# Byte addresses of the routed experts' weights, computed one tile ahead on TensorE's sequencer

## The chip, the cores and the metric

The kernel runs on one core of a Trainium2 chip (trn2). The metric is the device time of one execution in microseconds (us); the median of several runs is compared. TensorE (PE) multiplies, VectorE (DVE), ScalarE (ACT) and GpSimd (POOL) work on elements, SyncE (SP) issues most DMAs. Each engine has a sequencer that reads its instructions one after the other; instructions on registers are carried out there.

## The reference, cut to what matters

A small vision tower: 32 images become 37 tokens each of width 192; a linear attention block, a mixture of experts (MoE), a causal attention block and a second block with routed widths follow. The change touches only the MoE block:

```python
def _expert(xf, W1, W2, W3):
    gate = jnp.minimum(xf @ W1, LIMIT)
    up = jnp.clip(xf @ W3, -LIMIT, LIMIT)
    return jax.nn.silu(gate) * up @ W2
...
_, indices = jax.lax.top_k(routed_scores, K)         # K = 2 of E = 8 experts
...
y = _expert(flat, w1s, w2s, w3s)                     # shared expert, all tokens
routed = jnp.einsum('td,te->td', out_e, combine)     # the two chosen experts, weighted
return (y + routed).reshape(B, T, D)
```

D is 192, the inner width is 768, and there are 1184 tokens.

## The kernel before, in words

**Tiles.** Tokens are handled in tiles of 128 rows. Ten tiles (`SHARED_TILES`) go through the shared expert; 26 tiles (`ROUTED_TILES`) hold the (token, expert) pairs sorted by expert, each tile of one expert alone. In the order of PE, seven shared tiles come first, then the 26 routed ones, then three shared ones.

**Weights.** Each weight is held in float16 as a high part and a low part, so that products of float16 come near float32. The first-layer weights of all eight experts lie in three arrays `w13` (L134) indexed by expert, gate or up (`m`), and column; the second-layer weights in two arrays `w2r` (L135). The shared expert has its own arrays `w13s` and `w2s`, whose addresses are constants.

**One tile on PE.** `turn_rows` (L574 on) transposes the gathered rows of the next tile by six small products (L580, L583, L584). `gate_up` calls `first_layer` four times (L592 to L603: two halves `g` of the width, gate and up `m`); each makes three blocks of 128 columns with five products each, so 60 products of 128x128 by 128 columns (L602), with the weights as the stationary operand. `down` (L610 to L620) makes the second layer of the tile in front: six blocks `f` of three products with 192 columns each, so 18 products (L619), with the weights as the moving operand. In the loop over routed tiles the order is: `turn_rows(q + 1)`, `gate_up(q, e)`, every fourth tile `word_of` (a load of the next word of expert numbers into a register, L717), then `down(q - 1, behind)`.

**The other engines in the stage.** For each tile ACT copies the transposed rows (L982), applies silu to the gate (L989), converts the hidden rows to float16 (L998) and scales the result (L1005). DVE clips the up half (L1281), multiplies (L1284) and makes the low part (L1289). POOL gathers the rows of a tile by an indirect DMA (L414) into one of four buffers, as soon as PE has turned the tile that was in it. SP stores results (L328). First-layer banks and hidden rows are doubled, and `down` of a tile waits (`M["lo"]`, L611) for rows whose first layer ended one `gate_up` earlier.

Of the kernel before, what the change touches and what calls it, by code (L numbers as in the profile page):

```python
# [5 lines left out]
F32 = mybir.dt.float32  # L6
F16 = mybir.dt.float16
I32 = mybir.dt.int32
ALU = mybir.AluOpType
ACT = mybir.ActivationFunctionType  # L10
AX = mybir.AxisListType

P = 128
SLOT = 64
NIMG, NTOK, D, NH, HD = 32, 37, 192, 12, 16
# [12 lines left out]
FFN = 768  # L28
# [3 lines left out]
EXPERTS, TOPK = 8, 2  # L32
SHARED_TILES = -(-NIMG * NTOK // P)

ROUTED_TILES = (NIMG * NTOK * TOPK - EXPERTS) // P + EXPERTS
# [7 lines left out]
GROUP = 4  # L43
# [4 lines left out]

XSCALE, WSCALE = 16.0, 16.0

UNITS = 6

# [5 lines left out]
class Place:  # L59
# [3 lines left out]
        self.nc, self.at = nc, start  # L63

    def take(self, name, shape, dt=F32):
        size = {F32: 4, I32: 4, F16: 2}[dt]
        for n in shape[1:]:
            size *= n
        t = self.nc.alloc_sbuf_tensor_at(name, shape, dt, offset=self.at)[tuple(slice(None) for _ in shape)]
        self.at += -(-size // 32) * 32  # L70
        return t

def vit(nc, x_patches, tok_w, tok_pos, tok_onehot, tok_addrows, l0_qkv, l0_proj, ident_in, hmask17,
# [10 lines left out]
    with ExitStack() as ctx:  # L85
        def sem(name):
            return ctx.enter_context(nc.semaphore(name))
# [36 lines left out]
        wk = keep.take("wk", [P, TOPK, TILES])  # L124
        gather_at = keep.take("gather_at", [P, TOPK, TILES], I32)
        rows_at = keep.take("rows_at", [P, MTILES], I32)

        tile_experts = keep.take("tile_experts", [1, WORDS], I32)

        ex = Place(nc, keep.at)

        w13 = [ex.take(f"w13_{part}", [P, EXPERTS, 2, FFN], F16) for part in range(3)]  # L134
        w2r = [ex.take(f"w2r_{part}", [P, EXPERTS, 6, D], F16) for part in range(2)]  # L135
        routed_at = ex.at
        w13s = [ex.take(f"w13s_{part}", [P, 2, FFN], F16) for part in range(3)]
        w2s = [ex.take(f"w2s_{part}", [P, 6, D], F16) for part in range(2)]
# [84 lines left out]
        high16 = p2.take("high16", [P, PICKS], F16)  # L223
        slot_bits = p2.take("slot_bits", [P, PICKS], I32)
        p3 = Place(nc, sp1.at)
# [18 lines left out]
        pr_mm = sem("pr_mm")  # L244
        stage_in = [sem(f"stage_in{u}") for u in range(UNITS)]
        high_set = sem("high_set"); stage_free = sem("stage_free")
# [39 lines left out]
        def _(sp):  # L286
# [5 lines left out]
            def load_stage(e, u, at):  # L292
                if u < 4:
                    src, dst = moe_13[e, u], stage[at]
                else:
                    src, dst = moe_2[e, u - 4], stage[at][:, 0:3 * D]
                sp.dma_start(dst, src).then_inc(stage_in[at], 16)

            for u in range(UNITS):
                load_stage(0, u, u)  # L300
# [12 lines left out]
            for e in range(1, ALL):  # L313
                for u in range(3 if e == EXPERTS else UNITS):

                    sp.wait_ge(stage_free, UNITS * (e - 1) + u + 1)
                    load_stage(e, u, u)
# [19 lines left out]

            for u in range(3, UNITS):
                sp.wait_ge(stage_free, UNITS * EXPERTS + u - 2)
                load_stage(EXPERTS, u, u - 3)  # L340
# [41 lines left out]
        def _(pool):  # L382
# [16 lines left out]
            def root0(d, ready, done, place):  # L399

                pool.wait_ge(ready, d + 1)
                pool.tensor_tensor(place[1], place[0], neghalf, ALU.pow).then_inc(done, 1)

# [62 lines left out]
            def root(a, d, j, ready="ve", done="rs"):  # L466

                pool.wait_ge(a[ready], d + 1)
                pool.tensor_tensor(rs[j], ve[j], neghalf, ALU.pow).then_inc(a[done], 1)  # L469

# [6 lines left out]
            def attention_step(d, j, more):  # L477
# [5 lines left out]
                if d == 1:  # L483
                    pool.wait_ge(c2_in, 16 * len(fourth))
                    for c in range(2):
                        ins = pool.tensor_tensor(beta4[:, c], ranges[:, c], gb[:, c, 1:2].to_broadcast([P, 4]), ALU.mult)
                    ins.then_inc(beta4_set, 1)
                if 2 <= d < 6:
                    part = slice(2 * (d - 2), 2 * (d - 2) + 2)
                    pool.tensor_tensor(w_f2s[:, part], w_f2[:, part, 0, :], w_f2[:, part, 1, :], ALU.add).then_inc(w2_set, 1)  # L490

# [13 lines left out]
        def _(pe):  # L505
# [68 lines left out]
            def turn_rows(q):  # L574
                pe.wait_ge(xg_in[q % XGS], 16 * (q // XGS) + 16)
                if q > 0:
                    pe.wait_ge(M["xt"], q)
                src = xg[q % XGS]
                o = banks[:, 0].bitcast(F16)
                pe.transpose(o[:, 0:P], src[:, 0:P], ident16)  # L580
                for i, c0 in ((1, P), (3, D + P)):
                    for half in range(2):
                        pe.transpose(o[64 * half:64 * half + 64, P * i:P * i + P], src[:, c0:c0 + 64], ident16)  # L583
                pe.transpose(o[:, 2 * P:3 * P], src[:, D:D + P], ident16).then_inc(M["xt_mm"], 1)  # L584

            def first_layer(q, e, g, m):

                b, free, done = ((1, "silu", "gate_mm"), (3, "clip", "up_mm"))[m]
                pe.wait_ge(M["xt"], q + 1)
                if q > 0:  # L590

                    pe.wait_ge(M[free], 2 * q + g - 1)  # L592
                for f in range(3):
                    o = banks[:, b + g, P * f:P * f + P]
                    c0 = P * (3 * g + f)

                    for i, (part, x) in enumerate(((0, 0), (0, 2), (1, 0), (2, 1), (2, 3))):
                        if e is None:
                            w = w13s[part][:, m, c0:c0 + P]
                        else:  # L600
                            w = w13[part][:, bass.ds(e, 1), m, c0:c0 + P].rearrange("p o f -> p (o f)")  # L601
                        mm = pe.matmul(o, w, xt16[q % 2][:, x, :], start=(i == 0), stop=(i == 4))  # L602
                mm.then_inc(M[done], 1)  # L603

            def gate_up(q, e=None):
                for g in range(2):
                    for m in range(2):
                        first_layer(q, e, g, m)

            def down(q, e=None):  # L610
                pe.wait_ge(M["lo"], 2 * q + 2)  # L611
                o = banks[:, 5 + q % 2, 0:D]
                for f in range(6):
                    for i, (hx, wx) in enumerate(((0, 0), (1, 0), (0, 1))):
                        if e is None:
                            w = w2s[wx][:, f, :]
                        else:
                            w = w2r[wx][:, bass.ds(e, 1), f, :].rearrange("p o d -> p (o d)")  # L618
                        mm = pe.matmul(o, eh[q % 2][:, hx, f, :], w, start=(f == 0 and i == 0), stop=(f == 5 and i == 2))  # L619
                mm.then_inc(M["y_mm"], 1)  # L620

# [70 lines left out]
            def rows_by_place():  # L692
# [6 lines left out]
                mm.then_inc(rows_mm, 1)  # L699

            down(0)
            for q in range(2, SHARED_FIRST):
                if q < SHARED_FIRST - 1:
                    turn_rows(q + 1)
                if q == 3:
                    places()
                gate_up(q)
                if q == SHARED_FIRST - 2:
                    rows_by_place()
                down(q - 1)  # L710
# [5 lines left out]
            def word_of(n):  # L716
                return pe.value_load(tile_experts[0:1, n:n + 1], min_val=0, max_val=WORD_MAX)  # L717

            word = word_of(0)
            behind = None  # L720
            for r in range(ROUTED_TILES):
                q = SHARED_FIRST + r
                e = (word // EXPERTS ** (r % GROUP)) % EXPERTS
                turn_rows(q + 1)
                gate_up(q, e)
                if r % GROUP == GROUP - 1 and r + 1 < ROUTED_TILES:

                    word = word_of(r // GROUP + 1)
                down(q - 1, behind)
                behind = e  # L730
            for q in range(ROUTED_END, MTILES):
                if q + 1 < MTILES:
                    turn_rows(q + 1)
                gate_up(q)
                down(q - 1, behind)
                behind = None
# [410 lines left out]
        def _(dve):  # L1147
# [13 lines left out]
            def less_mean_over_deviation(dst, src, mean, root, done):  # L1161
                for t in range(2):
                    ins = dve.tensor_scalar(dst[:, t, 0:D], src[t], mean[:, t, 0:1], root[:, t:t + 1], ALU.subtract, ALU.mult)  # L1163
                ins.then_inc(done, 1)

            def low(e, u, at, n):
# [7 lines left out]
                else:  # L1174
# [3 lines left out]
                    src = stage[at][:, 0:3 * D].rearrange("p (c d) -> p c d", c=3)  # L1178
                dve.scalar_tensor_tensor(lo, src, WSCALE, hi, ALU.mult, ALU.subtract).then_inc(stage_free, 1)

# [569 lines left out]
```

## Time and profile before

| | us |
|---|---|
| median of 3 runs | 673.93 |
| lowest and highest | 671.8, 678.29 |
| the profiled execution, its own time | 673.3 |
| its span from first to last instruction | 671.5 |
| mean granted TensorE clock | 0.976 |
| PE busy | 612.6 (91%) |
| DVE busy | 442.7 (66%) |
| ACT busy | 301.8 (45%) |

### The profile page before, as it was taken

The page shows a single profiled execution, that of the slowest core. Times are in us where ns is not written, and L with a number is a line of the kernel's source. Part 1 is how long each engine was busy: PE and PEld are TensorE (multiplying, and loading weights), DVE is VectorE, ACT ScalarE, POOL GpSimd, SP SyncE. Part 2 cuts the span into 40 slices and gives each one's busy share as a digit, 9 for nine tenths or more (in the row PEclk, how much of TensorE's full clock was granted, in tenths as well). Part 3 has the DMA queues.
Part 4 walks back from the last instruction along what each step waited for, and adds up shares of the span by engine and source line. Part 5 has one row for each costly group of instructions (what it writes and reads, how often), then busy time and mean ns, then how long its engine had stood idle before and what let it go on. Part 6 is the DMA issues. An engine that isn't in the chain of part 4 may idle for free.

```text
span 671.5 us, 16840 instructions
## 1 busy us (share of the span) xinstructions
PE 612.6 (91%) x6367; PEld 540.5 (80%) x6367; DVE 442.7 (66%) x1150; ACT 301.8 (45%) x610; POOL 115.9 (17%) x147
## 2 busy tenths in 40 slices
PE   4899999887699999999999979999879999999996
PEld 4889999777688777777787978779868898888985
DVE  0388999888966445555444658777775677776651
ACT  0134453477334444444343455455325545556443
POOL 2111110320051111111110433534010000000000
PEclk9899999898899999999999989999979999999999
DMA  8266665632012112101110271211000000000000
GB/s 302 74 210 217 210 214 189 195 117 75 10 52 68 55 37 67 37 25 34 30 35 16 54 239 39 49 24 24 2 0 2 8 8 8 1 8 9 8 8 7
DMA packets 26552, 46.44 MB, mean 69 GB/s; under 512 B 5931, under 2 KB 16815, under 8 KB 26223
## 3 DMA queue, kind: packets, MB, share of 16 engines
q1 hardware_dynamic: 21934, 32.41, 15.0%
q0 software_dynamic: 4544, 12.98, 7.6%
q8 instruction: 55, 0.90, 0.6%
q14 instruction: 19, 0.15, 0.1%
HBM read 39.35 MB, written 6.02 MB: 68 GB/s over the span
## 4 chain that ended last, share of the span: by engine, by line
PE 75%; DVE 13%; ACT 5%; issue 3%; DVEq 2%; DMA 2%; POOL 0%; SPq 0%; ACTq 0%
PE banks L602 19%; PE banks L619 7%; PE banks L893 5%; PE banks L511 4%; PE banks L517 4%; PE banks L521 4%; PE banks L522 3%; PE banks L759 3%; PE banks L760 3%; PE banks L794 3%; PE banks L748 3%; PE banks L749 2%; PE banks L866 2%; PE banks L867 2%; PE banks L783 2%
## 5 line engine op out<-in xcount | busy, mean ns | idle before, releaser
L602 PE MATMUL banks<-xt,w 128*128 128x128 f16 x1560 | 122.1, 219 | 0.4
L602 PEld LDWEIGHTS banks<-xt,w 128*128 x1560 | 97.6, 96 | 21.7 <-issue 2.8
L1281 DVE TENSOR_SCALAR upc<-banks 128x384 f32<-128x384 f32 x72 | 40.0, 556 | 83.1 <-PE banks L602 83.1
L414 POOL DMA_INDIRECT xg<-moe_rows_in,rows_at x36 | 37.0, 1027 | 173.3 <-PE banks L584 130.9
L932 ACT COPY xc<-banks 128x512 f32<-128x512 f32 x48 | 27.7, 585 | 87.1 <-PE banks L511 87.1
L998 ACT CAST eh<-h 128x384 f16<-128x384 f32 x72 | 36.4, 508 | 63.6 <-DVE h L1284 63.6
L989 ACT ACTIVATE sil<-banks 128x384 f32<-128x384 f32 x72 | 34.8, 492 | 61.7 <-PE banks L602 44.7
L469 POOL TENSOR_TENSOR rs<-ve,neghalf 128x2 f32<-128x2 f32 x24 | 18.7, 777 | 188.6 <-DVE ve L1159 188.6
L619 PE MATMUL banks<-w2r,eh 128*128 x468 | 44.2, 247 | 3.2 <-issue 3.2
L602 PE MATMUL banks<-xt,w13s 128*128 128x128 f16 x600 | 39.7, 229 | 6.3 <-DVE upc L1281 6.3
L1284 DVE SCALAR_TENSOR_TENSOR h<-sil,upc 128x384 f32<-128x384 f32 x72 | 40.2, 558 | 5.3 <-ACT sil L989 2.8
L602 PEld LDWEIGHTS banks<-xt,w13s 128*128 128x128 f16 x600 | 37.5, 103 | 7.0 <-issue 6.9
L1289 DVE TENSOR_TENSOR eh<-h,eh 128x384 f16<-128x384 f32 x72 | 39.8, 555 | 3.7
L517 PE MATMUL banks<-w_tok,patches 128*128 128x192 f32 x192 | 39.4, 363 | 2.4 <-DMA patches<-x_patches_dram 2.4
L619 PEld LDWEIGHTS banks<-w2r,eh 128*128 128x128 f16 x468 | 33.0, 97 | 10.3 <-issue 4.5
L517 PEld LDWEIGHTS banks<-w_tok,patches 128*128 128x128 f32 x192 | 35.3, 212 | 3.9 <-issue 3.1
L463 POOL DMA_INDIRECT got<-moe_rows_out,gather_at x32 | 31.1, 970 | 35.1 <-DMA moe_rows_out<-ysb 26.4
L1480 DVE TENSOR_TENSOR vx<-banks,m_v 111x408 f32<-111x408 f32 x32 | 17.1, 577 | 26.8 <-PE banks L760 26.8
L1068 ACT ACTIVATE kx<-banks,m_k 128x296 f32<-128x296 f32 x48 | 20.9, 507 | 29.3 <-PE banks L749 29.2
L893 PE MATMUL banks<-w_f2s,hid 128*128 128x192 f32 x192 | 33.3, 330 | 0.0
L1163 DVE TENSOR_SCALAR xn<-h,mv,rs 128x192 f32<-128x192 f32 (+1 forms) x64 | 22.4, 392 | 16.5 <-POOL rs L469 14.3
L893 PEld LDWEIGHTS banks<-w_f2s,hid 128*128 128x128 f32 x192 | 31.0, 190 | 0.5
(241 smaller groups left out, 1343.1 us busy)
## 6 DMA issues: line engine op xcount, KB each, us to landing
stage<-moe_dram SPq DMA_DIRECT2D x28, 384.0 KB, 3.8
patches<-x_patches_dram POOLq DMA_DIRECT2D x16, 384.0 KB, 3.6
w<-moe_dram SPq DMA_DIRECT2D x16, 288.0 KB, 4.3
moe_rows_out<-ysb SPq DMA_DIRECT2D x36, 96.0 KB, 1.6
w<-moe_dram SPq DMA_DIRECT2D x8, 384.0 KB, 4.3
moe_rows_in<-rows SPq DMA_DIRECT2D x8, 192.0 KB, 3.8
w_f<-ffn_w_dram SPq DMA_DIRECT2D x1, 1536.0 KB, 10.5
w_f<-ffn_w_dram SPq DMA_DIRECT2D x1, 1484.0 KB, 6.9
```

Source lines behind the costliest of these rows:

```text
L414: pool.indirect_dma_start(out=xg[b], out_offset=None, in_=xs[0:2 * P * duos, :], in_offset=bass.IndirectOffsetOnAxis(ap=rows_at[:, q:q + 1 ...
L463: pool.indirect_dma_start(out=got[:, k, 2 * d + i, :], out_offset=None, in_=ys[0:ROUTED_TILES * P, :], in_offset=bass.IndirectOffsetOnAxis ...
L517: mm = pe.matmul(bank(j, 0)[:, t * D:(t + 1) * D], patches[t][:, c, :], w_tok[:, c, :], start=(c == 0), stop=(c == 5))
L602: mm = pe.matmul(o, w, xt16[q % 2][:, x, :], start=(i == 0), stop=(i == 4))
L619: mm = pe.matmul(o, eh[q % 2][:, hx, f, :], w, start=(f == 0 and i == 0), stop=(f == 5 and i == 2))
L893: pe.matmul(bank(j, 3 * t)[:, 0:D], hid[j][:, c, 2 * t:2 * t + 2, :].rearrange("p i s -> p (i s)"), w_f2s[:, c, :], start=(c == 0), stop=F ...
L932: act.copy(cols[j].rearrange("p c n -> p (c n)"), bank(j, b)).then_inc(done, 1)
L989: act.activation(sil[g], banks[:, 1 + g, 0:3 * P], ACT.Silu, scale=1 / (XSCALE * WSCALE)).then_inc(M["silu"], 1)
L998: act.copy(eh[q % 2][:, 0, 3 * g:3 * g + 3, :].rearrange("p f n -> p (f n)"), h32[g]).then_inc(M["hi"], 1)
L1281: dve.tensor_scalar(upc[g], banks[:, 3 + g, 0:3 * P], LIMIT * XSCALE * WSCALE, -LIMIT * XSCALE * WSCALE, ALU.min, ALU.max).then_inc(M["cli ...
L1284: dve.scalar_tensor_tensor(h32[g], sil[g], SILU_LIMIT, upc[g], ALU.min, ALU.mult).then_inc(M["h"], 1)
L1289: dve.tensor_tensor(eh[q % 2][:, 1, 3 * g:3 * g + 3, :].rearrange("p f n -> p (f n)"), h32[g], eh[q % 2][:, 0, 3 * g:3 * g + 3, :].rearran ...
```

## The change

All routed weights lie in one array `weights` of bytes, expert after expert (13,824 bytes each), and `w13` and `w2r` are views of it. In place of the expert's number, PE's loop carries `at`, the byte offset of the expert. An address is then `at` plus one constant. The 36 sums of the first layer of the coming tile stand in `down` of the tile in front, six ahead of each block's three products, behind the two sums of that block itself; for the first routed tile they stand ahead of the loop. Neither products nor transfers nor waits are added or removed.

```diff
+LAYER1, LAYER2 = 2 * 2 * FFN, 2 * 6 * D
+EXPERT_BYTES = 3 * LAYER1 + 2 * LAYER2
+LAST_COLUMN = 2 * (P - 1)
...
-        w13 = [ex.take(f"w13_{part}", [P, EXPERTS, 2, FFN], F16) for part in range(3)]
-        w2r = [ex.take(f"w2r_{part}", [P, EXPERTS, 6, D], F16) for part in range(2)]
+        weights_at = ex.at
+        weights = ex.take("weights", [P, EXPERTS * EXPERT_BYTES], U8)
+        by_expert = weights.bitcast(F16).rearrange("p (e n) -> p e n", e=EXPERTS)
+        w13 = [by_expert[:, :, 2 * FFN * part:2 * FFN * (part + 1)].rearrange("p e (m f) -> p e m f", m=2) for part in range(3)]
+        w2r = [by_expert[:, :, 6 * FFN + 6 * D * part:6 * FFN + 6 * D * (part + 1)].rearrange("p e (c d) -> p e c d", c=6) for part in range(2)]
...
+            def addresses(at, f):
+
+                for g, m in ((f // 3, 0), (f // 3, 1)):
+                    for part in range(3):
+                        pe.compute_val(at + (weights_at + column_bytes(part, g, m, f % 3) + LAST_COLUMN))
...
-                            w = w13[part][:, bass.ds(e, 1), m, c0:c0 + P].rearrange("p o f -> p (o f)")
+                            w = weights[:, bass.ds(at + column_bytes(part, g, m, f), 2 * P)].bitcast(F16)
...
-            def down(q, e=None):
+            def down(q, at=None, coming=None):
                 pe.wait_ge(M["lo"], 2 * q + 2)
                 o = banks[:, 5 + q % 2, 0:D]
                 for f in range(6):
+                    if at is not None:
+                        for wx in range(2):
+                            pe.compute_val(at + (weights_at + second_bytes(wx, f)))
+                    if coming is not None:
+                        addresses(coming, f)
...
+            def bytes_of(word, r):
+                return (word // EXPERTS ** (r % GROUP)) % EXPERTS * EXPERT_BYTES
+
             word = word_of(0)
-            behind = None
+            behind, at = None, bytes_of(word, 0)
+            for f in range(6):
+                addresses(at, f)
             for r in range(ROUTED_TILES):
                 q = SHARED_FIRST + r
-                e = (word // EXPERTS ** (r % GROUP)) % EXPERTS
                 turn_rows(q + 1)
-                gate_up(q, e)
+                gate_up(q, at)
                 if r % GROUP == GROUP - 1 and r + 1 < ROUTED_TILES:
 
                     word = word_of(r // GROUP + 1)
-                down(q - 1, behind)
-                behind = e
+                coming = bytes_of(word, r + 1) if r + 1 < ROUTED_TILES else None
+                down(q - 1, behind, coming)
+                behind, at = at, coming
```

## Rows read from the trace of the kernel before

**Rows 1.** The page: busy time by engine, and the chain by engine and line

```profile
PE 612.6 (91%) x6367; PEld 540.5 (80%) x6367; DVE 442.7 (66%) x1150; ACT 301.8 (45%) x610; POOL 115.9 (17%) x147
...
PE 75%; DVE 13%; ACT 5%; issue 3%; DVEq 2%; DMA 2%; POOL 0%; SPq 0%; ACTq 0%
```

**Rows 2.** Stretches of the routed stage: us, busy (x) per engine, PEclk, DMA share

```profile
222.20:248.60 26.40, 25.73 (x331) 20.59 (x327) 12.83 (x24) 10.61 (x23) 3.78 (x4) 1.00 0.11 32
...
327.00:353.00 26.00, 25.50 (x328) 20.43 (x326) 12.72 (x24) 10.42 (x23) 3.78 (x4) 1.00 0.12 32
```

**Rows 3.** Waits in 190:372: us in total, times, longest us

```profile
DVE upc L1281 <- PE banks L602: 78.0, 50, 2.5
...
PE banks L619 <- issue: 3.2, 6, 0.6
...
PE banks L580 <- ACT xt L982: 0.8, 1, 0.8
```

**Rows 4.** Timeline of PE, two routed tiles, one with the load of a word

```profile
241.81 4.68 PE L602 MATMUL banks<-xt,w 128*128 128x128 f16 x60
247.00 1.71 PE L619 MATMUL banks<-w2r,eh 128*128 x18 [0.50 <-issue]
...
249.04 4.68 PE L602 MATMUL banks<-xt,w 128*128 128x128 f16 x60
253.57 1.69 PE L619 MATMUL banks<-w2r,eh 128*128 x18
...
255.55 4.76 PE L602 MATMUL banks<-xt,w 128*128 128x128 f16 x60
```

**Rows 5.** Timeline of PE at the end of the stage: last routed tiles, shared tiles

```profile
368.25 1.67 PE L619 MATMUL banks<-w2r,eh 128*128 x18
...
370.21 3.51 PE L602 MATMUL banks<-xt,w13s 128*128 128x128 f16 x60
373.56 1.65 PE L619 MATMUL banks<-w2r,eh 128*128 x18
375.05 0.22 PE L580 MATMUL banks<-ident,xg 128*128 128x128 f16 x1
...
378.85 1.65 PE L619 MATMUL banks<-w2s,eh 128*128 128x192 f16 x18
380.33 3.51 PE L602 MATMUL banks<-xt,w13s 128*128 128x128 f16 x60
```

**Rows 6.** Line L602 in 249.0:255.5, one tile: ns min/median/max, first and last start

```profile
L602 PEldq ALU_OP  x24: 32/32/32, 249.0 to 255.4; - x24
L602 PEldq FUSED_REGOPS  x12: 46/46/147, 249.1 to 255.2; - x12
```

**Rows 7.** Line L619 in 253.70:254.50, between products of one `down`

```profile
L619 PEldq FUSED_REGOPS  x4: 46/46/46, 253.8 to 254.5; - x4
```

**Rows 8.** Line L619 in 373.2:373.8, behind a first layer without register instructions

```profile
L619 PEld LDWEIGHTS banks<-w2r,eh x4: 98/98/98, 373.5 to 373.7; 128*128 128x128 f16 x4
...
L619 PEldq FUSED_REGOPS  x3: 46/46/46, 373.3 to 373.8; - x3
```

**Rows 9.** Line L717 in 246.2:247.0, the load of a word; then PEld's timeline

```profile
L717 PEldq TENSOR_LOAD <-tile_experts x1: 304/304/304, 246.2 to 246.2; - x1
L717 PEldq FUSED_REGOPS  x1: 151/151/151, 246.6 to 246.6; - x1
L717 PEldq SEQ_ASSERT  x1: 18/18/18, 246.8 to 246.8; - x1
...
246.99 1.54 PEld L619 LDWEIGHTS banks<-w2r,eh 128*128 128x128 f16 x18 [0.67 <-issue]
```

**Rows 10.** Timeline of PE where the routed stage starts

```profile
195.05 0.22 PE L580 MATMUL banks<-ident,xg 128*128 128x128 f16 x1 [0.77 <-ACT xt L982]
...
195.61 1.06 PE L602 MATMUL banks<-xt,w 128*128 128x128 f16 x12
```

More of the change, by code:

```diff
@@ L8 @@
 I32 = mybir.dt.int32
+U8 = mybir.dt.uint8
 ALU = mybir.AluOpType
@@ L65, in take @@
     def take(self, name, shape, dt=F32):
-        size = {F32: 4, I32: 4, F16: 2}[dt]
+        size = {F32: 4, I32: 4, F16: 2, U8: 1}[dt]
         for n in shape[1:]:
@@ L584, in turn_rows, with column_bytes, second_bytes, first_layer @@
                 pe.transpose(o[:, 2 * P:3 * P], src[:, D:D + P], ident16).then_inc(M["xt_mm"], 1)
-            def first_layer(q, e, g, m):
+            def column_bytes(part, g, m, f):
+                return LAYER1 * part + 2 * (FFN * m + P * (3 * g + f))
+            def second_bytes(part, f):
+                return 3 * LAYER1 + LAYER2 * part + 2 * D * f
+            def addresses(at, f):
+                for g, m in ((f // 3, 0), (f // 3, 1)):
+                    for part in range(3):
+                        pe.compute_val(at + (weights_at + column_bytes(part, g, m, f % 3) + LAST_COLUMN))
+            def first_layer(q, at, g, m):
                 b, free, done = ((1, "silu", "gate_mm"), (3, "clip", "up_mm"))[m]
@@ L597, in first_layer, with gate_up @@
                     for i, (part, x) in enumerate(((0, 0), (0, 2), (1, 0), (2, 1), (2, 3))):
-                        if e is None:
+                        if at is None:
                             w = w13s[part][:, m, c0:c0 + P]
                         else:
-                            w = w13[part][:, bass.ds(e, 1), m, c0:c0 + P].rearrange("p o f -> p (o f)")
+                            w = weights[:, bass.ds(at + column_bytes(part, g, m, f), 2 * P)].bitcast(F16)
                         mm = pe.matmul(o, w, xt16[q % 2][:, x, :], start=(i == 0), stop=(i == 4))
                 mm.then_inc(M[done], 1)
-            def gate_up(q, e=None):
+            def gate_up(q, at=None):
                 for g in range(2):
                     for m in range(2):
-                        first_layer(q, e, g, m)
-            def down(q, e=None):
+                        first_layer(q, at, g, m)
+            def down(q, at=None, coming=None):
                 pe.wait_ge(M["lo"], 2 * q + 2)
@@ L613, in down @@
                 for f in range(6):
+                    if at is not None:
[3 more added lines that the diff above has]
+                        addresses(coming, f)
                     for i, (hx, wx) in enumerate(((0, 0), (1, 0), (0, 1))):
-                        if e is None:
+                        if at is None:
                             w = w2s[wx][:, f, :]
                         else:
-                            w = w2r[wx][:, bass.ds(e, 1), f, :].rearrange("p o d -> p (o d)")
+                            w = weights[:, bass.ds(at + second_bytes(wx, f), 2 * D)].bitcast(F16)
                         mm = pe.matmul(o, eh[q % 2][:, hx, f, :], w, start=(f == 0 and i == 0), stop=(f == 5 and i == 2))
```

## The prediction

> **What bounds the kernel now.** First the page: PE is busy 91% of the span and makes up 75% of the chain that ended last [rows 1]. The change touches the routed tiles alone, so the stretches of that stage come next: PE busy 25.73 of 26.40 us, DVE 12.83, ACT 10.61, clock 1.00 throughout [rows 2]. The waits say the same: DVE waited 78.0 us for first-layer products, and PE waited for another engine once, 0.8 us; besides that it stood six times for "issue", 3.2 us in all [rows 3]. So the stage runs at PE's pace.
>
> PE, or its sequencer? A routed first layer starts at 249.04 and its second layer at 253.57: 4.53 us for 60 products. A shared first layer has the same 60 products with constant addresses and takes 373.56 - 370.21 = 3.35 us [rows 4, 5]. Per product that is 75 ns against 56. What the routed one has more is 36 register instructions, 12 FUSED_REGOPS of 46 ns and 24 ALU_OP of 32 ns [rows 6], 1.32 us by their own durations. They take 1.18 us of PE's time: almost nothing of them lies beside the array's work. The second layer also has register instructions when routed, 12 a tile, and yet they cost nothing: from its first product to the next transposes a routed `down` takes 375.05 - 373.56 = 1.49 us, and one of the shared expert from 378.85 to the next first layer at 380.33 takes 1.48 [rows 5]. Its products have 192 columns and last 1.48/18 = 82 ns, which leaves the sequencer time.
>
> **The stage as it is.** From the first routed product at 195.61 [rows 10] to 368.25 [rows 5] are 172.6 us for 26 tiles. Six of them load a word: 249.04 - 241.81 = 7.23 us where the next takes 255.55 - 249.04 = 6.51 [rows 4], so 0.7 us each, 4.2 together. The others: (172.6 - 4.2) / 26 = 6.48 us.
>
> **Part 1: register instructions leave the first layer.** What a tile costs then is in the trace: from 368.25 to 373.56 runs a tile with a routed second layer (its own 12 register instructions included) and a first layer without any, 5.31 us [rows 5]. DVE, ACT and the stores do their full work there, and PE waited for none of them. Gain: 6.48 - 5.31 = 1.17 us a tile, 30.4 us in 26.
>
> The sequencer needs more than these durations. From the load of a word, at 246.2 (a start shown to a tenth), to the first load of weights at 246.99 stand instructions of 304, 151 and 18 ns and one more FUSED_REGOPS of about 50 [rows 9]: some 0.75 us for 0.52 of durations, so four gaps of about 56 ns. Between products of one `down` the FUSED_REGOPS start (254.5 - 253.8)/3 = 0.233 us apart [rows 7]; less 46 + 32 and two gaps of 56, three products cost the sequencer 43 ns. After the change a block costs it 67 + 56 + 39 + 56 + 43 = 261 ns, and the array 3 x 82 = 246. The sequencer becomes the slower one by 15 ns; five blocks make 0.08 us a tile. If two FUSED_REGOPS followed each other with no gap, nothing; by 92 and 31, 0.17.
>
> **Part 3: the expert's offset.** Division, remainder and multiplication now stand ahead of `down`, not beside the transposes. A FUSED_REGOPS with a division and a remainder is the 147 ns one of the tile [rows 6]. So the first block waits for 147 + 56 + 60 + 56 = 319 ns of register work (eleven operations in two instructions). What covers it is the sequencer's lead: behind a first layer without register instructions the first FUSED_REGOPS of `down` starts at 373.3 and its first load of weights at 373.5 [rows 8], 0.19 us with the digits that are shown. Uncovered: 0.13 us a tile, between nothing and 0.32 if there were no lead.
>
> The Trainium skill ("TensorE: Matmul & The Clock Gate", table at the top) gives PE's queue a depth of 64. If the sequencer could be that far ahead, the 0.13 would be hidden and the sum below 3.4 us lower. The row shows a lead of about 0.2 us, four products, so it goes by the row.
>
> **Part 4: small things.** The load of a word every fourth tile stays, with the check that holds the sequencer; 4.2 us stay. The 36 sums ahead of the loop cost about 6 x (67 + 56) + 200 ns = 0.9 us, but there the sequencer has to wait for ACT's copy until 195.0 anyway, over 1 us after the check of the first word; PE's 0.77 us of idling belongs to that [rows 10]. I put it at nothing, and at 0.9 without that cover. The layout of weights by expert changes no length of any write or read of a partition: nothing. No DMA is issued or moved, and SP's and POOL's queues are as before; a gather is issued four tiles ahead of its use.
>
> **The sum.** A tile takes 5.31 + 0.08 + 0.13 = 5.52 us, 26 take 143.5, with the words 147.7: 24.9 less than 172.6. All behind the stage moves up with it. The profiled execution (673.3, span 671.5, 1.8 us around it) would be at 648.4; it lies 0.6 under the median of the runs. Against the median of 673.93: **649.0 us**.
>
> **What is late next.** `down` waits for DVE's low part. Its chain behind the last product of a first layer is clip, multiply, convert and low part, four steps near 0.5 us, and it has the transposes and a whole first layer of 3.35 us to lie beside. DVE would go from 12.8/26.4 = 49% [rows 2] to 58%.
>
> **The rivals.**
>
> A, the pack isn't full: two of the eight sums stay single. A block costs 67 + 56 + 2 x 88 + 43 = 342 ns, 96 over the array's, 0.58 a tile; the tile takes 6.0 and the gain is 12 us: **662**. For it: in the kernel before, additions stand single in the trace (24 of 36). Against: there products stand between them.
>
> B, slower than before: the sums stay single. Eight cost 8 x 88 + 43 = 747 ns a block, 501 over 246, 3.0 us a tile; a tile takes 8.4, 26 with the words 223 us: **724**. The point from which it decides: the gain of 1.17 us is 195 ns a block, so a block of over 441 ns loses, which is (441 - 43)/88 = 4.5 instructions. Five or more for the eight sums, and the kernel is slower. For it: nothing but that the price of a lone instruction is over twice its duration. Against: with nothing between them these are what the packing is made for.
>
> C, the change doesn't do what it says: the sum in the first layer isn't recognised as the one computed ahead, and is made again. First layer with three ALU_OP a block, 96 ns in place of 110, so 0.15 less a tile; the second layer 0.21 more: **675.5**. Against: base plus 254 bytes is what the built program adds already.
>
> D, another engine or a chain is next and a tile cannot go below 6.0 us: gain 0.48 a tile, **661**. For it: only two tiles in a row show 5.3. Against: PE didn't wait once in them, with the same work on DVE and ACT, each far from full.
>
> E, a floor under pairs of load and product. The first-layer products cannot run closer than they do now, so leaving the register instructions out gains nothing and the second layer pays 0.21: **679**. Against it stand the 60 products in 3.35 us of the shared tiles [rows 5]. The Trainium skill ("TensorE: Matmul & The Clock Gate", Back-to-back issue gap) gives about 81 ns for such pairs at 128 columns, 4.86 us for 60; the trace contradicts it in both kinds of tile, with 56 and 75 ns.
>
> **How the numbers follow.** Forecast 0.78, A 0.08, B 0.04, C 0.05, D 0.04, E 0.01. The range of the forecast: with parts 2 and 3 at nothing the gain is 30.4, and a little of the word's stall may hide behind the lead, 641; with 92 and 31 ns and no lead, 0.17 + 0.32 + 5.31 = 5.8 a tile, 656. To take in A and D it goes to 662. About 1% (6.7 us) is what a measurement of this kernel can tell from no change. Faster by more: forecast, A and D, 0.90. Within: C and E, and 679 is just inside, 0.06. Slower: B, 0.04.
>
> **What would show it.** In the changed kernel's profile: no PEldq rows left at L602's place (right for part 1); 60 routed first-layer products in 3.35 to 3.4 us, against 4.53; twelve FUSED_REGOPS in a `down` and no ALU_OP, six near 67 ns (part 2); `down` to transposes 1.55 to 1.6 us, and an "issue" idle of about 0.1 us in front of it (part 3), 0.5 to 0.7 with a word. Routed stage near 148 us. Wrong if PE waits for DVE or ACT between 196 and 344 us, if ALU_OP rows stand in `down`, or if the first layer stays above 3.5 us.

## The result, and the profile after

The changed kernel takes 639.88 us (median of 4 runs, 637.82 to 642.33), the kernel before 675.73 in the runs beside it: a ratio of 0.948, 95% interval 0.944 to 0.952. On another chip it was 639.52 against 676.08, 0.946 (0.943 to 0.948). It is faster, by 36 us where 25 were forecast, and 1.1 us below the low end of the range.

The page of the changed kernel: busy time by engine, then the chain.

```profile
PE 581.8 (91%) x6367; PEld 535.6 (84%) x6367; DVE 442.7 (69%) x1150; ACT 301.0 (47%) x610; POOL 115.3 (18%) x147
...
PE 73%; DVE 13%; ACT 5%; DMA 3%; issue 3%; DVEq 2%; POOL 0%; SPq 0%; POOLq 0%; ACTq 0%
```

The counts of products are those of before [rows 1]. PE's share of the span is still 91%: its busy time and the span shrank together.

PE's timeline in the routed stage, the tile at 218.25 being one with the load of a word:

```profile
214.90 3.51 PE L622 MATMUL banks<-xt,weights 128*128 128x128 f16 x60
218.25 1.67 PE L644 MATMUL banks<-weights,eh 128*128 x18
...
220.21 3.51 PE L622 MATMUL banks<-xt,weights 128*128 128x128 f16 x60
223.56 1.65 PE L644 MATMUL banks<-weights,eh 128*128 x18
...
225.50 3.51 PE L622 MATMUL banks<-xt,weights 128*128 128x128 f16 x60
...
334.80 1.65 PE L644 MATMUL banks<-weights,eh 128*128 x18
```

Against [rows 4]: a first layer takes 3.35 us (218.25 - 214.90), not 4.53, exactly as for a shared tile [rows 5]. A tile takes 5.29 (225.50 - 220.21), and the one with a word 5.31, where before it was 7.23. No "issue" stands ahead of any `down`. A stretch of this stage (us, busy and count by engine, PEclk, DMA share, GB/s) shows PE without a gap, where before it had some [rows 2]:

```profile
233.00:259.00 26.00, 26.00 (x416) 24.66 (x414) 15.96 (x30) 13.53 (x30) 4.72 (x5) 1.00 0.28 65
```

The register instructions of the changed kernel in one `down` (line L636 are the packed sums at a block's head, L604 the rest of them), in 243.0:245.4; columns are count, ns min/median/max, first and last start:

```profile
L636 PEldq FUSED_REGOPS  x6: 74/74/148, 243.7 to 245.2; - x6
...
L604 PEldq FUSED_REGOPS  x6: 42/42/69, 243.9 to 245.3; - x6
```

That is the form expected: no ALU_OP, two packed instructions a block, of 74 and 42 ns where I took 67 and 39. Seen beside the products of that `down` (L644 in 244.0:244.8), the reader has the point on which the prediction turned:

```profile
L644 PEld LDWEIGHTS banks<-weights,eh x3: 98/98/98, 244.7 to 244.8; 128*128 128x128 f16 x3
```

The first register instruction starts at 243.7, the first load of weights for it at 244.7. The sequencer is 1 us ahead of the array. This distance is called the lead below.

**Where the time went in the profiled executions.** From the first routed product to the `down` behind the last one: 334.80 - 197.42 = 137.4 us against 172.6, 35.3 less. The stage starts 1.8 us later than before and what follows it lasts 2.4 us longer (305.7 against 303.3), in parts that the change does not touch. 35.26 - 1.81 - 2.45 = 31.0, the difference of the spans (671.5, 640.5). A second profile of the changed kernel (`changed_again` below) has a span of 636.1 us: the stage takes 135.8 us there (194.72 to 330.48), 36.9 less than before, it starts 0.9 us earlier than before, and what follows it again lasts 2.3 us longer. Why the rest lasts longer behind the shorter stage is open.

### The profile page after: what moved, and what is told of

It is laid out like the page before. It is cut to its first block, busy times and chain, and to the rows that moved or that the text cites. A ratio compares the mean times of both kernels' runs of the same rounds, so it can differ in the third digit from the quotient of the medians.

```text
span 640.5 us, 15906 instructions
## 1 busy us (share of the span) xinstructions
PE 581.8 (91%) x6367; PEld 535.6 (84%) x6367; DVE 442.7 (69%) x1150; ACT 301.0 (47%) x610; POOL 115.3 (18%) x147
## 4 chain that ended last, share of the span: by engine, by line
PE 73%; DVE 13%; ACT 5%; DMA 3%; issue 3%; DVEq 2%; POOL 0%; SPq 0%; POOLq 0%; ACTq 0%
PE banks L622 15%; PE banks L644 7%; PE banks L923 5%; PE banks L529 4%; PE banks L519 4%; PE banks L525 4%; PE banks L530 4%; PE banks L824 3%; PE banks L789 3%; PE banks L790 3%; PE banks L778 3%; PE banks L779 3%; PE banks L896 2%; PE banks L897 2%; PE banks L813 2%
## 5 line engine op out<-in xcount | busy, mean ns | idle before, releaser
L622 PE MATMUL banks<-xt,weights 128*128 128x128 f16 x1560 | 93.0, 221 | 0.0
L622 PEld LDWEIGHTS banks<-xt,weights 128*128 x1560 | 89.9, 99 | 0.0
L644 PE MATMUL banks<-weights,eh 128*128 x468 | 43.1, 246 | 0.0
L525 PE MATMUL banks<-w_tok,patches 128*128 128x192 f32 x192 | 37.4, 350 | 2.6 <-DMA patches<-x_patches_dram 2.6
L644 PEld LDWEIGHTS banks<-weights,eh 128*128 128x128 f16 x468 | 36.9, 98 | 1.6
L525 PEld LDWEIGHTS banks<-w_tok,patches 128*128 128x128 f32 x192 | 33.3, 202 | 4.2 <-issue 3.3
L824 PEld LDWEIGHTS banks<-vx,pt 111*64 111x64 f32 x512 | 22.9, 142 | 12.1 <-ACT pt L1109 11.3
```

The source lines that it names most:

```text
L525: mm = pe.matmul(bank(j, 0)[:, t * D:(t + 1) * D], patches[t][:, c, :], w_tok[:, c, :], start=(c == 0), stop=(c == 5))
L824: mm = pe.matmul(o, pt[j][:, g % 2, 2 * t + g // 2, SLOT * im:SLOT * im + SLOT], vx[j][:, 2 * im + t, V_COLS3 * g:V_COLS3 * g + V_COLS3], ...
```

## The experiments

Two theories at the start. **T**: PE's sequencer runs ahead of the array by a fixed number of products as long as its own work is the lighter one. Register work costs nothing until it exceeds the array's over a tile, or stands in a burst (register instructions with no product between them) longer than the lead of about 0.95 us. **R**, the prediction's own model: the lead is 0.19 us, and what is beyond it costs its time. Further rivals have a letter of their own where they come up.

### Is it the layout, or how the sums are packed?

`bytes_in_place`, against the changed kernel:

```diff
-                    if at is not None:
-                        for wx in range(2):
-                            pe.compute_val(at + (weights_at + second_bytes(wx, f)))
-                    if coming is not None:
-                        addresses(coming, f)
...
-            for f in range(6):
-                addresses(at, f)
```

> Weights in one array of bytes, but each address sum right in front of the product that needs it, as in the kernel before: per first-layer block three lone additions in place of one packed instruction and two lone ones. Theory T (TensorE's sequencer is the slower one in a routed first layer, and only its total per tile and bursts beyond its lead cost time): a block of five products costs it about 337 ns against 380 before, so a tile takes 5.8 to 6.0 us in place of 6.48 and the kernel about 660 us (656 to 664). Rival L (the layout and the simpler sums bring the gain, not the place): 640 us.

Measured: 669.63 us, 0.990 of before (0.983 to 0.996). Most of the gain is gone, and L with it: one addition in place of three operations is worth 7 us. T's range of 656 to 664 us missed too, by 5.6 us. The timeline of this run:

```profile
227.56 4.49 PE L622 MATMUL banks<-xt,weights 128*128 128x128 f16 x60
232.05 1.65 PE L639 MATMUL banks<-weights,eh 128*128 x18
...
233.98 4.52 PE L622 MATMUL banks<-xt,weights 128*128 128x128 f16 x60
```

The first layer still takes 4.49 us. It has 36 register instructions as before, 35 of them lone additions of 32 ns, and the sequencer spends far more on them than their durations: a block of three comes to about 0.34 us, as expected. I had left out the waits on semaphores, four in a first layer, each about 0.1 us of the sequencer: 12 x 0.34 + 4 x 0.1 = 4.5 us. A tile takes 233.98 - 227.56 = 6.42 us where T had 5.8 to 6.0.

`packed_in_place`, against the changed kernel:

```diff
-                    if coming is not None:
-                        addresses(coming, f)
...
+                if at is not None:
+                    for f in range(3):
+                        for part in range(3):
+                            pe.compute_val(at + (weights_at + column_bytes(part, g, m, f) + LAST_COLUMN))
                 for f in range(3):
                     o = banks[:, b + g, P * f:P * f + P]
```

> The nine sums of each quarter of a first layer stand packed (six and three) ahead of its 15 products, in the tile's own first layer; nothing is computed a tile ahead. Theory T: a quarter costs the sequencer about 0.56 us against 0.84 of the array, the burst of 0.23 us is under the lead of 0.95, so 640 us, the same as the changed kernel. Rival R (the lead is 0.19 us, as the prediction had it): 0.04 us four times a tile and the 0.7 us at each load of a word stay, 648 us. Rival P (the sums have to stand a tile ahead, beside the second layer): 650 us or more.

Measured: 639.13 us, 0.944 (0.937 to 0.950); every tile takes 5.28 or 5.29 us. So the sums need not stand a tile ahead, nor beside the second layer: P falls, and R with it. Then the layout was taken away as well:

`packed_three_arrays`, against the kernel before:

```diff
+        w13_at = [ex.at + part * EXPERTS * 2 * FFN * 2 for part in range(3)]
...
+                if e is not None:
+                    for f in range(3):
+                        c = FFN * m + P * (3 * g + f)
+                        first = e * (2 * FFN) + c if c else e * (2 * FFN)
+                        for part in range(3):
+                            pe.compute_val(first * 2 + (w13_at[part] + 2 * (P - 1)))
                 for f in range(3):
                     o = banks[:, b + g, P * f:P * f + P]
```

> The kernel before with its three arrays of first-layer weights and the expert's number, and one thing added: the addresses of a quarter of a first layer are computed together ahead of its 15 products, in three packed instructions of six, six and three operations (twelve a tile and no lone addition in the first layer). The second layer is as before. Theory T: 0.4 us of the sequencer a quarter, a quarter lasts 0.84 us on the array, the lead stays; 640 us, the same as the changed kernel, without the array of bytes and without sums a tile ahead. Rival L (the layout is needed, since a sum in place of three operations is what brings the gain): 650 us or more.

Measured: 639.5 us, 0.947 (0.944 to 0.950). The whole gain, from seven lines added to the kernel before, with more operations on registers than the changed kernel has. Its register instructions in the first layer (all tiles: count, ns) and its timeline:

```profile
L599 PEldq FUSED_REGOPS  x312: 51/74/153, 195.8 to 330.4; - x156
...
222.71 3.51 PE L609 MATMUL banks<-xt,w 128*128 128x128 f16 x60
226.06 1.65 PE L626 MATMUL banks<-w2r,eh 128*128 x18
...
227.99 3.51 PE L609 MATMUL banks<-xt,w 128*128 128x128 f16 x60
```

Twelve instructions a tile (312/26) in four groups of three, in place of 36, each in front of a product [rows 6]. A tile takes 227.99 - 222.71 = 5.28 us.

### How long a burst does the lead hold?

`one_lump` takes the sums out of `down` and computes all 36 of a tile ahead of its transposes (`for f in range(6): addresses(at, f)` at the head of the loop).

> All 36 sums of a tile in one lump of packed instructions, ahead of its transposes: 0.8 to 0.95 us of register work without a product between. Theory T (lead of 0.9 to 1.0 us, about 17 products): hidden wholly or but for 0.1 us a tile, 640 to 643 us. Rival R (lead 0.19 us): 0.7 us a tile, 18 us more, about 660 us.

Measured: 639.22 us, 0.944 (0.938 to 0.949). Its seven packed instructions in 229.7:230.8, and PE beside them:

```profile
L604 PEldq FUSED_REGOPS  x7: 51/74/145, 229.7 to 230.7; - x7
...
226.37 3.51 PE L622 MATMUL banks<-xt,weights 128*128 128x128 f16 x60
229.72 1.65 PE L642 MATMUL banks<-weights,eh 128*128 x18
231.66 3.51 PE L622 MATMUL banks<-xt,weights 128*128 128x128 f16 x60
```

About 1.1 us of register work without a product, and the tile takes 5.29. R's 660 us are far off. T with a lead of 0.95 us would have had some of it uncovered, and nothing is. The lump stands behind a `down`: it starts at 229.7 and the transposes behind it at 231.21, 1.5 us later, about the time of 17 products of 82 ns (1.4 us). The lead is a number of products, so it lasts longer where the products do (see the last section).

`three_packs`, against the changed kernel:

```diff
-                    if coming is not None:
-                        addresses(coming, f)
...
                     for i, (hx, wx) in enumerate(((0, 0), (1, 0), (0, 1))):
+                        if coming is not None:
+                            for n in (2 * i, 2 * i + 1):
+                                pe.compute_val(coming + (weights_at + column_bytes(n % 3, f // 3, n // 3, f % 3) + LAST_COLUMN))
```

> The six sums of a block stand two and two and two ahead of its three products, so a block has three packed instructions with products between, about 0.34 us of the sequencer against 0.246 of the array. Theory T: the second layer falls 0.56 us behind and with the first block about 0.75, under the lead of 0.95, which the next first layer builds again: 640 us. Rival R (no such lead, the second layer runs at the sequencer's pace): 0.6 us a tile more, 655 to 660 us.

Measured: 646.89 us, 0.955 (0.949 to 0.961): neither number. The timeline tells why:

```profile
229.31 3.51 PE L622 MATMUL banks<-xt,weights 128*128 128x128 f16 x60
232.66 1.65 PE L645 MATMUL banks<-weights,eh 128*128 x18
234.63 3.51 PE L622 MATMUL banks<-xt,weights 128*128 128x128 f16 x60
237.98 2.40 PE L645 MATMUL banks<-weights,eh 128*128 x18
```

A plain tile takes 234.63 - 229.31 = 5.32 us here, the two plain ones behind a word up to 5.46; the `down` at 237.98, behind the load of a word, takes 0.75 us longer than the one at 232.66. The burst of the word has used up the lead, and the 18 separated packs of that `down` find none. This is T's mechanism, but T's sum had left out that bursts add up: six such tiles make 4.6 us, and excesses of up to 0.2 us in the others the rest. The lead is one store for all bursts between two refills.

### The same load of a word, with and without a lead

One edit in the kernel before (`before_words`) and in the changed one (`after_words`); `after_two_words` makes the load twice:

```diff
-                if r % GROUP == GROUP - 1 and r + 1 < ROUTED_TILES:
+                if r + 1 < ROUTED_TILES:
...
-                    word = word_of(r // GROUP + 1)
+                    word = word_of((r + 1) // GROUP)
```

> The kernel before with the word of expert numbers loaded for every routed tile in place of every fourth: 19 more loads with their checks. Theory T (before, the sequencer is the slower one for the whole tile and has no lead in it): 0.65 to 0.7 us for each, 12 to 14 us slower, about 689 us. Rival W (a load of a word costs time wherever it stands or nowhere): the same difference as in the changed kernel.

> The changed kernel with the word loaded for every routed tile. Theory T: load, checks and the first two packed instructions are a burst of about 0.95 us, just under the lead of 0.93 to 0.98; 0.02 us a tile as the six such tiles show now, 640 to 641 us. Rival R (lead 0.19 us): 0.7 us each, 13 us slower, 653 us.

> The changed kernel with the word loaded twice for every routed tile, the second load being the one that is used. Theory T: the burst is about 1.6 us, 0.6 to 0.65 more than the lead holds, in 25 tiles 15 to 16 us: 655 us. Rival S (what counts is only whether the sequencer's work in a whole tile is under the array's 5.29 us; here it is about 4.5): 641 us.

Measured: 687.11 us in the kernel before, 1.016 of it (1.013 to 1.019), 11 us more for 19 loads, 0.58 each. In the changed kernel 642.69 (0.951, 0.948 to 0.953), 3.2 us more than its 639.52 on the same chip, 0.17 each. With two loads 656.56 (0.970, 0.967 to 0.972), 17 us more. So one load costs 0.58 us where there is no lead, 0.17 where there is, and the second one, beyond the lead, 0.56 ((656.56 - 642.69)/25). The routed stages of the profiles, without the scatter of the rest of the kernel, say 0.62, 0.09 and 0.68 us. T's forecasts missed by 1 to 2 us each (12 to 14 us more, 640 to 641 and 655). W falls, since the same load costs unequal times; R falls, since it had 653 us for `after_words`; S falls, since it had 641 us for `after_two_words`: a burst beyond the lead costs time even where the sequencer's work of a whole tile would fit. Ahead of a `down`, `before_words` and `after_two_words` show what `after_words` (third row) doesn't, PE idle for "issue":

```profile
243.73 1.76 PE L619 MATMUL banks<-w2r,eh 128*128 x18 [0.50 <-issue]
```

```profile
241.00 1.83 PE L644 MATMUL banks<-weights,eh 128*128 x18 [0.43 <-issue]
```

```profile
241.41 1.73 PE L644 MATMUL banks<-weights,eh 128*128 x18
```

### The wait at the start of the stage

In the changed kernel's profile PE idles for 2.09 us ahead of the second routed tile's transposes, and the first layer behind it runs partly at half clock, the lower of the two levels (1.2 GHz; granted 0.57 in 198:202, full elsewhere in the stage), 4.98 us for 3.35:

```profile
196.96 0.23 PE L588 MATMUL banks<-ident,xg 128*128 128x128 f16 x1 [2.09 <-DMA xg<-moe_rows_in,rows_at]
...
197.42 5.14 PE L622 MATMUL banks<-xt,weights 128*128 128x128 f16 x60
202.40 1.65 PE L644 MATMUL banks<-w2s,eh 128*128 128x192 f16 x18
```

In the kernel before it was 0.77 us, for ACT's copy [rows 10].

> The changed kernel itself on this chip, to compare with: 640 us, 0.947 of before. Its profile shows whether the 2.1 us wait for gathered rows ahead of the second routed tile's transposes, and the half clock behind it, come again or not.

Measured: 639.52 us. The wait for the gathered rows came again (2.0 us), the half clock did not. Of the other profiles `three_packs` and `before_words` have 2.0 us, `after_words` 1.7, and `packed_in_place`, `one_lump`, `bytes_in_place` and `packed_three_arrays` 0.8. It falls one way or the other with and without sums a tile ahead, and what decides it is open.

`late_turn`, against the changed kernel:

```diff
-                turn_rows(q + 1)
+                if r > 0:
+                    turn_rows(q + 1)
                 gate_up(q, at)
+                if r == 0:
+                    turn_rows(q + 1)
```

> The changed kernel, but the transposes of the second routed tile stand behind the first layer of the first one, not ahead of it. The 0.8 to 2.1 us that TensorE idles there for gathered rows or for ScalarE's copy go beside that first layer: 638 to 639 us. Rival: the same wait comes back elsewhere (ScalarE's silu of the first routed tile now stands behind the later copy), 640 us or more.

Measured: 639.2 us (639.03 to 639.53), 0.947 (0.944 to 0.950). The wait for rows is gone; in its place the first routed layer waits for ScalarE's silu, so a wait came back elsewhere, as the rival had it:

```profile
195.61 3.51 PE L622 MATMUL banks<-xt,weights 128*128 128x128 f16 x60 [1.16 <-ACT sil L1022]
```

The difference to the changed kernel is below what can be told. It is the one version that looked better on paper, and it isn't measurably.

## Why the prediction was wrong

**What bounds the kernel: right.** PE's pace, and in it the sequencer's register work. But I drew from 75 against 56 ns a product that instructions cost their durations in the first layer and nothing in the second. The traces show it otherwise. Before, the sequencer's work of a whole tile was the longer one, and it had no lead. In the plain routed tile of [rows 4] the first register instruction of `down` starts only 0.1 us ahead of its first load of weights:

```profile
L619 PEldq FUSED_REGOPS  x1: 46/46/46, 253.5 to 253.5; - x1
L619 PEld LDWEIGHTS banks<-w2r,eh x1: 95/95/95, 253.6 to 253.6; 128*128 128x128 f16 x1
```

In the changed kernel it is 1 us in the same place. Without a lead every register instruction lengthens the tile. The runs show this for those of the first layer (`packed_three_arrays`) and for a load ahead of `down` (`before_words`); for `down`'s own it is argued, not shown. With a lead none does, as long as no burst exceeds it.

**Part 1: right.** First layer 3.35 us as forecast; a tile settles at 5.29 for 5.31.

**Part 2: right in form and size, wrong in effect.** Two packed instructions a block, 74 and 42 ns for 67 and 39, 0.25 us of the sequencer for 0.261. But the 0.08 us a tile that I put on the path are beside the array's work.

**Part 3 is the step that failed: "the first FUSED_REGOPS of `down` starts at 373.3".** It doesn't. The stretch that I looked at began at 373.2, and another instruction of that `down` stands at its very edge, in a line that [rows 8] leaves out:

```profile
L619 PEldq ALU_OP  x3: 32/32/32, 373.2 to 373.7; - x3
```

Taken from 372.0 on, line L619 of the kernel before gives:

```profile
L619 PEldq FUSED_REGOPS  x5: 46/46/46, 372.6 to 373.6; - x5
L619 PEldq ALU_OP  x4: 32/32/32, 372.7 to 373.4; - x4
L619 PEld LDWEIGHTS banks<-w2r,eh x2: 98/98/98, 373.5 to 373.6; 128*128 128x128 f16 x2
```

The first is at 372.6, and the one at 373.3 belongs to the fourth block. The lead was 0.93 us (0.9 with the digits that are shown), not 0.19, and [rows 8] had shown the lead of an instruction three blocks further on. Everything that I let the short lead leave uncovered was covered: 0.13 us of part 3 and 0.08 of part 2 a tile, 5.5 us in all.

**Part 4: the load of a word, "4.2 us stay": wrong for the same reason.** They went almost whole (7.23 us before, 5.31 now, where a plain tile takes 5.29). `before_words`, `after_words` and `after_two_words` price it with and without the lead. The sums ahead of the loop cost nothing that can be told: `packed_in_place` has none and takes 639.13 us.

**A counting error in the stage's length.** From the first routed product to the end of the last first layer are 25 periods and one first layer, not 26 tiles: (172.6 - 4.6 - 4.2)/25 = 6.55 us, not 6.48. The forecast made 26 x 5.31 = 138.1 us of the stage, where 25 x 5.31 + 3.35 = 136.1 is the count: about 2 us.

Together: the forecast gain of 24.9 us and the three errors, 5.5 + 4.2 + 2, make 36.6 us. Tiles of 5.29 in place of 5.31 make it 37.1, and the stage of `changed_again` is 36.9 shorter than before. In the first profile 1.6 us of half clock go off, 35.5, where 35.3 are measured. The low end of the range, 641, had parts 2 and 3 at nothing (673.9 - 30.4 = 643.5) and only 2.5 of the word's 4.2 us hidden, and it had the counting error; what follows the stage then lasted 2.4 us longer, which no part had, and brought the miss down to 1.1 us.

**The rivals.** A and C did not happen: the packs are full and the sums are found again. D did not: DVE and ACT kept up at 5.29. E is refuted by 60 products in 3.35 us at routed tiles too. B's point of decision, 4.5 instructions a block, rests on the model without a lead; it was not tried, but `three_packs` with three instructions a block lost 7 us of 36, and `bytes_in_place`, with 35 lone additions a tile in the first layer, all but 7 of them.

## What to carry to other kernels

Compare the sequencer's work of a whole period with the array's, not instruction by instruction. Where it is longer, all register work is paid. Where it is shorter, register work is free up to the lead: the bursts between two refills count together against it, here 17 products, and what exceeds it is paid (`after_two_words`, `three_packs`). Compute addresses in packs, not one in front of each product; here that alone gave 36 us. And before a lead is read off a trace, look at a stretch that starts well before the first instruction of the group.

## What the runs showed of the hardware that was not expected

The lead is a number of products. In a full first layer the first register instruction of `down` stands 0.98 us ahead of the first second-layer product, in this kernel and in `packed_in_place` and `one_lump` alike; at 56 ns a product that is 17. Where part of the stretch ran at half clock the same instruction stood 1.20 us ahead, and it is still about 17 products. In `one_lump`, the lump that stands behind products of 82 ns was 1.5 us ahead, 17 products again. In the kernel before it was 0.1 us in every routed tile, one product or none. The two stretches (us, busy and count by engine, PEclk, DMA share, GB/s):

```profile
201.20:202.40 1.20, 1.20 (x21) 1.20 (x20) 0.09 (x1) 0.66 (x2) 0.00 (x0) 0.83 0.24 59
243.72:244.70 0.98, 0.98 (x21) 0.98 (x19) 0.63 (x2) 0.63 (x2) 0.00 (x0) 1.00 0.09 30
```

21 products touch the second stretch; one lasts 219 ns in the records, so four of them had begun before it. 17 products with their loads are 34 instructions. The Trainium skill ("TensorE: Matmul & The Clock Gate", table at the top) has 64 for PE's queue; the runs show about half of that as what covers register work.

A packed instruction of two, six and six operations with a remainder and a division takes 42, 74 and about 148 ns, so an operation more costs some 8 ns, while a lone one of 32 ns in front of a product holds the sequencer for about 112: 36 register instructions in this way and four waits of 0.1 us make the 4.49 us of first layer in `bytes_in_place`.
